# Other chunks kept in plain float32, a first chunk in four pieces, and three small reorderings

### Which function is being tuned?

```python
def layernorm(x): ...                                # over the last axis, eps 1e-5
def attn(x):                                         # x (2, 2048, 1024)
    y = conv1d(x, conv_w, "SAME", 3 taps) + conv_b   # 1024 -> 3 * 256
    q, k, v = split(y, 3)                            # in blocks of 128 tokens
    qh, kh, vh = q @ wq + bq, k @ wk + bk, v @ wv + bv   # 16 heads of 64
    p = softmax(where(causal, qh @ kh.T / 8, -1e9))  # inside each block
    o = (p @ vh) @ wo + bo                           # -> 256
    return o @ proj_w + proj_b                       # -> 1024
def ffn(x):
    base = x @ W_base.T + b_base
    a = softmax(x @ W_gate.T) - sigmoid(x @ W_thr.T + b_thr) / 8
    w = a * (a >= 0); w = w / where(w.sum() == 0, 1, w.sum())
    return base + 2 * einsum("ner,ne,eor->no", einsum("nd,erd->ner", x, A), w, B)
x = layernorm(x + attn(x))
out = layernorm(x + ffn(x))
```

### Which lines change?

Chunks 1, 4 and 7 are the plain ones, instead of 3, 5 and 7. Chunk 0 of the first sweep goes in four pieces instead of three, its x is split in two halves, and each of its first pieces waits for its own row of weights. V part 4 is projected behind the q projection of head pair 0, part 5 behind the projections of head pair 1; the high parts of wo are made behind each of `k_out(0)` and `q_out(0)`. VectorE copies the last probs_T ahead of the low part of ffn_w chunk 3. The first chunk of the middle bank's base products stands ahead of `transpose_h`. The last block is normed in three pieces, and ScalarE's queue stores the third.

```diff
 PIECES = ((0, 1), (3,), (2,))
-WHOLE = (3,5,7)
+FIRST_PIECES = ((0,), (1,), (3,), (2,))
+WHOLE = (1,4,7)
 SPLIT = [c for c in range(CC) if c not in WHOLE]
...
+    def out_parts(b):
+        return ((0, 512), (512, 1024)) if b < BLK - 1 else ((0, 512), (512, 768), (768, 1024))
...
     x_mixed, x_hi, x_lo = sem("x_mixed"), sem("x_hi"), sem("x_lo")
+    first_x_hi, first_x_lo = sem("first_outer_x_hi"), sem("first_outer_x_lo")
     w_step = sem("w_step")
...
+    def runs(c):
+        return PIECES if c else FIRST_PIECES
...
-        return len(PIECES) if n < CC else 1
+        return len(runs(n)) if n < CC else 1
...
         before = split_count(n - 1) if n else 0
-        return [(slice(run[0], run[-1] + 1), before + i + 1) for i, run in enumerate(PIECES)]
+        return [(slice(run[0], run[-1] + 1), before + i + 1) for i, run in enumerate(runs(n))]
...
                 sp.wait_ge(out_ready, 2 * b + h + 1)
-                cols = slice(h * ST, (h + 1) * ST)
+                cols = slice(*out_parts(b)[h])
                 sp.dma_start(out[b][:, cols], res[b % 2][:, cols]).then_inc(stored[b % 2], 16)
-        for i in range(2):
-            sp.wait_ge(stored[i], 32 * (BLK // 2))
+        sp.wait_ge(stored[0], 32 * (BLK // 2))
+        sp.wait_ge(stored[1], 32 * (BLK // 2) + 16)
...
         def split_x(c):
-            act.wait_ge(*((x_mixed, c) if c else (first_inner_mixed, 1)))
+            act.wait_ge(x_mixed, c)
             copy(xs[:, c, HI], mixed_x(c)[:]).then_inc(x_hi, 1)
+        def split_first_x(half):
+            act.wait_ge((first_mixed, first_inner_mixed)[half], 1)
+            pl = slice(2 * half, 2 * half + 2)
+            copy(xs[:, 0, HI, pl], mixed_x(0)[:, pl]).then_inc((first_x_hi, x_hi)[half], 1)
...
             if run.stop <= 2 and n == 0:
-                for loaded in first_w_loaded:
-                    act.wait_ge(loaded, 16)
+                act.wait_ge(first_w_loaded[part], 16)
             elif run.stop <= 2:
...
         nc.scalar.activation(table[:, 1:2], table[:, 0:1], ACT.Exp)
-        for c in SPLIT:
+        split_first_x(0)
+        split_piece(0, 0)
+        split_first_x(1)
+        for i in range(1, 4):
+            split_piece(0, i)
+        for c in SPLIT[1:]:
             split_x(c)
...
         v_out(3)
-        split_hi(JOB["wo", 0])
-        split_hi(JOB["wo", 1])
         act.wait_ge(bias_loaded, 16 * 5)
         k_out(0)
+        split_hi(JOB["wo", 0])
         q_out(0)
+        split_hi(JOB["wo", 1])
         exp_half(0, 0)
...
             split_hT(b)
+        last = slice(*out_parts(BLK - 1)[2])
+        act.wait_ge(out_ready, 2 * BLK + 1)
+        nc.scalar.dma_start(out[BLK - 1][:, last], res[1][:, last]).then_inc(stored[1], 16)
...
+        def split_first_x(half):
+            dve.wait_ge((first_x_hi, x_hi)[half], 1)
+            pl = slice(2 * half, 2 * half + 2)
+            tt(xs[:, 0, LO, pl], mixed_x(0)[:, pl], xs[:, 0, HI, pl].bitcast(F32),
+               ALU.subtract).then_inc((first_x_lo, x_lo)[half], 1)
...
             dve.wait_ge(rstd_ready[1], b + 1)
-            for h in range(2):
-                normed_rows(b, 1, res[b % 2][:, h * ST:(h + 1) * ST]).then_inc(out_ready, 1)
+            for a, z in out_parts(b):
+                normed_rows(b, 1, res[b % 2][:, a:z]).then_inc(out_ready, 1)
         mix_x(0)
-        split_x(0)
+        split_first_x(0)
+        split_piece(0, 0)
+        split_first_x(1)
         sum_w(0)
-        split_piece(0, 0)
+        split_piece(0, 1)
         mix_minus(0)
         mix_plus(0)
-        split_piece(0, 1)
         split_piece(0, 2)
+        split_piece(0, 3)
         mix_x(1)
...
         heads_out(HP - 2)
+        probsT_out(HP - 1)
         split_lo(JOB["f", 3])
-        probsT_out(HP - 1)
         split_lo(JOB["f", 4])
...
-                    for i, run in enumerate(PIECES):
-                        pe.wait_ge(x_hi, NTH[c] + 1)
+                    for i, run in enumerate(runs(c)):
+                        outer = c == 0 and run[0] < 2
+                        pe.wait_ge(first_x_hi if outer else x_hi, NTH[c] + 1)
                         pe.wait_ge(hi_done, pieces(c)[i][1])
...
                         if run[0] < 2:
-                            pe.wait_ge(x_lo, NTH[c] + 1)
+                            pe.wait_ge(first_x_lo if outer else x_lo, NTH[c] + 1)
                         else:
...
         project_one(0, wk, cs_k, ps_kt)
-        project_v(4)
         for kc in range(KC):
...
         project_one(0, wq, cs_q, ps_qt)
-        project_v(5)
+        project_v(4)
         pe.wait_ge(v_act_ready, 4)
...
         project_qk(1, (k_ready, 1), (q_ready, 1))
+        project_v(5)
         pe.wait_ge(masks, 2)
...
             base(b, 0, range(CC))
+            base(b, 1, range(1))
             transpose_h(b)
...
             early = CC // 2 if b < BLK - 1 else 3
-            base(b, 1, range(early))
+            base(b, 1, range(1, early))
             pe.wait_ge(hT_lo, b + 1)
...
```

### Where does the old version spend its time?

One profiled execution on the slowest core, in us unless ns is written; L12 is line 12 of the kernel. 1 busy time (PEld: TensorE's weight loads), 2 busy tenths in 40 slices (PEclk: granted clock), 3 DMA queues, 4 the chain that ended last, 5 costly groups with the idle time before them and its releaser, 6 DMA issues.

```text
span 239.5 us, 3865 instructions; the slowest of 8 cores (238.6 to 239.5 us)
## 1 busy us (share of the span) xinstructions
PE 224.6 (94%) x1442; PEld 197.7 (83%) x1442; DVE 188.0 (78%) x468; ACT 104.8 (44%) x257; POOL 9.3 (4%) x23
## 2 busy tenths in 40 slices
PE   7599999999999999899999999979999999999990
PEld 6598989898999988688787887658887989989880
DVE  2899998979879884549998989968978778547463
ACT  4355051407143577478979889835102002020000
POOL 2000000000000000300000000200000000000000
PEclk9999999999999999999999999999999999999999
DMA  6995416263474999570033635991000020020022
GB/s 149 298 303 170 148 77 175 90 166 102 130 221 135 271 309 340 130 148 0 3 101 99 197 105 125 190 247 78 3 0 0 3 87 2 0 90 0 0 88 88
DMA packets 9809, 29.14 MB, mean 122 GB/s; under 512 B 1856, under 2 KB 1856, under 8 KB 9792
## 3 DMA queue, kind: packets, MB, share of 16 engines
q1 hardware_dynamic: 9216, 26.81, 36.9%
q0 software_dynamic: 576, 2.10, 5.0%
HBM read 26.80 MB, written 2.10 MB: 121 GB/s over the span
## 4 chain that ended last, share of the span: by engine, by line
PE 60%; DVE 20%; issue 8%; ACT 6%; DMA 2%; POOL 0%; SPq 0%; POOLq 0%; DVEq 0%; ACTq 0%
PE bank L1012 13%; PE bank L1000 13%; PE bank L1209 12%; PE bank L1114 6%; PE bank L1105 3%; DVE scores_and_probs L740 3%; PE bank L1172 2%; DMA weight_stage<-in_conv_w_kv 2%; PE bank L1134 2%; DVE x_tile L643 2%; PE bank L1224 2%; ACT scores_and_probs L521 2%; PE bank L1160 2%; DVE ffn_w L643 2%; DVE weight_stage L643 1%
## 5 line engine op out<-in xcount | busy, mean ns | idle before, releaser
L1209 PE MATMUL bank<-ffn_w,x_T 128*128 128x512 f32 (+4 forms) x288 | 53.1, 340 | 0.0
L1209 PEld LDWEIGHTS bank<-ffn_w,x_T 128*128 128x128 f32 x288 | 46.5, 188 | 4.0
L1012 PE MATMUL bank<-x_split,conv_w_kv 128*128 128x256 f32 x240 | 32.2, 297 | 4.0 <-ACT conv_w_kv L438 4.0
L1012 PEld LDWEIGHTS bank<-x_split,conv_w_kv 128*128 128x128 f32 x240 | 31.2, 203 | 4.8 <-issue 4.4
L1000 PE MATMUL bank<-x_planes_whole,weight_stage 128*128 128x256 f32 x144 | 32.1, 379 | 0.0
L643 DVE TENSOR_TENSOR weight_stage<-weight_stage 128x512 f32<-128x512 f32 (+1 forms) x48 | 26.6, 557 | 5.4 <-DMA weight_stage<-in_conv_w_q 1.8
L1000 PEld LDWEIGHTS bank<-x_planes_whole,weight_stage 128*128 128x128 f32 x144 | 26.9, 190 | 3.4
L521 ACT ACTIVATE scores_and_probs<-scores_and_probs,score_neg_max 128x128 f32<-128x128 f32 x64 | 24.8, 391 | 3.2 <-DVE score_neg_max L745 3.2
L740 DVE CUSTOM_DVE_ANT_0 scores_and_probs<-bank,causal_mask 128x128 f32<-128x128 f32 x64 | 14.7, 286 | 6.4 <-PE bank L1134 6.3
L555 ACT ACTIVATE gate_small<-h_and_gate,gate_small 128x8 f32<-128x8 f32 x4 | 1.2, 301 | 35.3 <-DVE gate_small L824 35.3
L1012 PE MATMUL bank<-x_split,conv_w_q 128*128 128x256 f32 x120 | 15.4, 287 | 0.0
(11 more groups left out here) (102 smaller groups left out, 348.6 us busy)
## 6 DMA issues: line engine op xcount, KB each, us to landing
weight_stage<-in_conv_w_kv SPq DMA_DIRECT2D x7, 768.0 KB, 6.7
weight_stage<-in_ffn_w SPq DMA_DIRECT2D x8, 581.0 KB, 5.7
weight_stage<-in_conv_w_q SPq DMA_DIRECT2D x8, 384.0 KB, 5.3
x_raw<-in_xT SPq DMA_DIRECT2D x8, 257.0 KB, 6.4
x_tile<-in_proj_b SPq DMA_DIRECT2D x4, 512.0 KB, 9.0
x_tile<-in_x POOLq DMA_DIRECT2D x4, 512.0 KB, 8.1
out<-residual_sum SPq DMA_DIRECT2D x8, 256.0 KB, 2.5
weight_stage<-in_wv SPq DMA_DIRECT2D x2, 512.0 KB, 5.8
```

The lines of the kernel that those rows point to most:

```text
L1012: last = nc.tensor.matmul(banks[ACC[e][pl // 2]][:, pl % 2 * UQ:(pl % 2 + 1) * UQ], w[:, a, pl, f * P:(f + 1) * P], xs[:, c, b, pl, :], st ...
L1209: mm = nc.tensor.matmul(ps_f[b % 2][n][:, 0:z0 - a0], x1T[:, b % 2, a, kc, :], wf[kc][c][:, a0:z0], start=(kc == 0 and i == 0), stop=(n == ...
```

### How fast was the old version?

| | before |
|---|---|
| time, median of 3 (lowest to highest) | 241.54 us (241.53 to 241.63) |
| profiled execution | 241.8 us, span 239.5 |
| busy share of the span | TensorE 94%, its weight loads 83%, VectorE 78%, ScalarE 44%, GpSimd 4% |
| granted TensorE clock, mean of the core | 0.998 |
| 0 to 10 us | TensorE 5.50 busy, VectorE 4.69, DMA share 0.78 |
| 10 to 20 us | TensorE 10.00, VectorE 9.79, DMA share 0.85 |
| 20 to 30 us | TensorE 9.51, VectorE 9.72, DMA share 0.53 |
| 75 to 95 us | TensorE 20.00, VectorE 15.81, DMA share 0.97 |
| 95 to 110 us | TensorE 14.25, VectorE 8.57, DMA share 0.55 |

### Faster or slower?

The edit saved 1.8% of the run time.

The changed kernel takes 237.32 us (median; 237.06 to 237.35) against 241.53 before: ratio 0.9822, 95% interval 0.9803 to 0.9842, so 1.8% faster. The profiled execution took 237.06 us with a span of 235.0; before it was 241.8 and 239.5.

What follows compares the result with a forecast made beforehand. VectorE's splitting and mixing was taken to hold TensorE up at the head of the first sweep. Gains of 3.5 + 1.1 + 0.5 + 0.3 = 5.4 us gave 236.1 us, range 234.4 to 238.0.

Steps and rivals of the forecast that it cites:

- VectorE paces the head of the sweep, and plain chunk 1 frees it: First sweep: a split chunk costs VectorE about 7 us, TensorE 5.75; with chunk 1 plain, VectorE gets ahead; gain 3.5.
- small waits: First sweep behind chunk 0: about 0.6 us of waits on top of 43.7 for the other seven chunks.
- VectorE is the reason: Head of the first sweep before the change: three split chunks end at 29.22 us, not 25.96, because of VectorE.
- still follows VectorE: Chunk 0 of the first sweep: quartered, it starts nearer 7 us, but VectorE sets its end, put at 13.7.
- should stay dense: Second sweep: the same products as before, so no added waits and no loss.
- The way to the other side: Second sweep: chunk 4's load, slot free only after the first sweep, comes late; waits before projections, about 242.3 us; slower 0.04.
- Scores 1.36 us earlier, 1.1 kept: Head of the attention: moving v parts 4 and 5 starts scores and softmax 1.36 us earlier; 1.1 counted as gain.
- probs_T ahead of the low part of ffn_w, 0.5: Late attention: the earlier copy attacks a 1.17 us wait; VectorE owes the same work, so 0.5 us gain.
- Early base product and three-part store, +0.3: Last block: the base product ahead of the transpose and the store in three parts together gain 0.3 us.

### Why the time fell inside the range, with three steps wrong

The forecast was 236.1 us, in a range of 234.4 to 238.0, with 5.4 us gained; measured were 237.32 and 4.2. The main cause of the gain is the first sweep of the convolution, which ends at 57.35 us instead of 61.45, and it takes two parts of the change together. Plain chunk 1 lets VectorE get ahead, so that TensorE has no wait behind chunk 0. The four pieces let chunk 0 end sooner, at 13.57 us; with chunk 0 in three pieces and the rest of the change it ended at 16.51. With only the choice of plain chunks put back the kernel took 239.42 us; with only the four pieces of chunk 0 put back, 240.07; before, 241.53.

- **VectorE paces the head of the sweep, and plain chunk 1 frees it: right.** Behind chunk 0 the other seven chunks took 43.78 us without a wait; the forecast was 43.7 and 0.6 of small waits, which did not come. With chunks 3, 5 and 7 plain VectorE does hide what happens in chunk 0: twice the warm-up products brought chunk 0 down to 5.99 us and changed nothing in the time of the kernel before (ratio 0.9996).
- **"VectorE is the reason" and the end of chunk 0 "still follows VectorE": incomplete, and the step that failed in the mechanism.** The end came out as forecast, 13.57 us on the slowest core against 13.7, but there this is luck: VectorE was done with chunk 0 at 11.17, and TensorE took the 48 products without a wait between them. What set the end was TensorE's rate. Before the change TensorE stood idle for 2.4 to 3.5 us ahead of the first products and then took them slowly for some microseconds; on core 0 the granted clock was 0.50, the 1.2 GHz level, from 9 to 12 us. The four pieces shrink that idle time to between 0.5 and 0.7 us. On the slowest core of the changed kernel the first 16 products are slow even so (424 ns on average, against 288 behind them), but they start earlier and are fewer than the 25 of the kernel with chunk 0 in three pieces: of the 2.9 us by which chunk 0 ends sooner, 2.1 are the start and 0.9 the rate. The rate alone can give as much: with three pieces and 18 warm-up products instead of 9, chunk 0 starts at about 8 us, takes 5.99, and the kernel takes 237.39 us, the time of the change. On six of the eight cores the products are quick from the start, and the last 24 of chunk 0 do wait for weights that VectorE mixes first, as forecast. The 18 products both lengthen the warm-up and close the idle time; which of the two keeps the clock up was not separated, and 18 with the four pieces were not tried.
- **The second sweep "should stay dense": wrong, 1.1 us lost** (25.84 us instead of 24.74). Chunk 5 of q is now split, and its low part stood on VectorE behind the sums of the fourth tile and the mixing of chunk 6. With the low parts of chunks 5 and 6 directly behind their own mixing the sweep took 24.74 and the kernel 236.44. The way to the other side that the forecast named lay in this sweep, but at chunk 3 and the load of chunk 4; chunk 3 came in time, and the loss was an order of work.
- **Scores 1.36 us earlier, 1.1 kept: right.** The first scores started 1.36 us sooner and the second 1.0; with v parts 4 and 5 and the high parts of wo back where they stood, that 1.0 us was lost again. The kernel then took 238.64 us in one execution, 1.3 more, but part of this is a chunk 0 that ended later on the slowest core.
- **probs_T ahead of the low part of ffn_w, 0.5: right in kind, undersized.** From the second scores to attn_out the kernel took 54.32 us instead of 55.11, 0.8 less. With v and wo back in the old order and the early copy of probs_T kept, it took 54.21, so the gain does not come from v and wo. The copy of probs_T is what the change moves in that stretch; it was not tried alone.
- **Early base product and three-part store, +0.3: wrong sign, -0.3.** In the last block of the kernel before, TensorE did not wait for the transpose's input, so the base product put ahead of it only delayed the transpose, and TensorE then waited 0.18 us for h_weighted_T. From attn_out to the last norm it is 75.94 us instead of 75.65. The three norms took 1.19 us instead of 1.00, and from their end to the end of the span it is 2.68 us instead of 2.87, so norms and store together are even in these two profiles. With the same tail, the run with the plain chunks put back took 4.3 us from the last norm to the end, against 3.9 here; a gain from the three-part store is not shown. All of this is read from the traces.

By stages (first sweep, second sweep, scores, rest of the attention, last block) the sum is 4.1 - 1.1 + 1.0 + 0.8 - 0.3 = 4.5 us, the difference of the spans (239.5 - 235.0). Against the forecast's 5.4 the second sweep and the tail came out 1.7 us worse and the first sweep and probs_T 0.9 better; that the misses cancel in part is luck. The 4.2 us are the difference of the medians, 0.3 less than that of the two profiled spans.

### What carries over to other kernels?

Where two limits lie behind each other, undo the parts of a change both ways: here plain chunk 1 without the four pieces ended the first sweep 1.2 us sooner, the four pieces without it 1.1, and both together 4.1. Count the products in a stretch before you put slow products down to missing data: here a TensorE that was busy throughout, at 421 ns a product and 283 later, was short of clock, and more warm-up products up to the first data were as good as a finer split. Look for it on the slowest core of the changed kernel too, as a run that reaches the same time can reach it in another way. And when another chunk takes a longer path, look at every place where its extra step stands in another engine's queue, not only at the sweep that it was moved for.

### What did the hardware show that was not expected?

- The clock at the head of the sweep has a part in the spread between cores. With the change, chunk 1 starts between 12.3 and 13.4 us on the eight cores, as the products of chunk 0 are slow at first on cores 0 and 4 and wait for weights on the others, and the spans run from 233.3 to 235.0; the core with the latest start (13.41) is the slowest. With three pieces and 18 warm-up products chunk 1 starts between 13.6 and 14.0 and the spans lie between 234.4 and 234.9.
- The column of the granted clock can miss it. On core 7 of the kernel before it reads 1.00 while 20 products from 8.5 to 12.9 us take 419 ns on average, and those from 13.2 us on take 284. On core 0 of the changed kernel it reads 1.00 over the 16 products at 424 ns. The duration of equal products told more than the column.
